# First batch: 48 of 64 value rows on TensorE, two tiles ahead of the remaining indices; gate's layer norm on ScalarE and VectorE

## The diff under test

In the first batch TensorE filters value rows 0 to 47 (before: all 64) and VectorE rows 48 to 63. TensorE filters the top four groups of values before the queries are projected. VectorE's query filter is split in another way around the transposes. VectorE leaves `points(0)` after slot 34, takes tiles 0 and 1, and then does the rest of it; the slots of the other batches stay behind the tiles they stood behind. In the gate layer ScalarE normalizes all tiles in five of eight rounds and tiles 14 to 31 in the other three, and VectorE the rest, with `lrt` and `shift` in two buffers. `chosen` takes the peak from `max` of the logits, and ScalarE turns the eight best into their exponentials, so that the second pass by `max` goes.

```diff
@@ norm_moments and norm_scales are token_norm without its last loop, and beside them:
+def norm_scales(dve, step, mv, ve, root, shift, scratch, s_std, s_scale, round_):
+    dve.wait_ge(s_std, round_)
+    inverse_root(dve, step, root, ve, scratch)
+    step(dve.scalar_tensor_tensor(shift, mv[:, :, 0], -1.0, root, ALU.mult, ALU.mult))
+    dve.sem_inc(s_scale, 1)
+def norm_tiles(dve, step, src, dst, mv, root, tiles):
+    for t in range(tiles):
+        ins = dve.tensor_scalar(dst[:, t, :], src[:, t, :], mv[:, t, 0:1], root[:, t:t + 1], ALU.subtract, ALU.mult)
@@ first_layers
-        alone = [("qkv", (f, g), 5 + i) for i, f in enumerate((1, 2, 0)) for g in range(NG)] + [("vf", g, 9) for g in range(NG)]
+        VF = 6
+        alone = [("qkv", (f, g), 4 + f) for f in (1, 2) for g in range(NG)] + [("vf", g, 7) for g in range(NG // 2)]
+        alone += [("qkv", (0, g), 8) for g in range(NG)] + [("vf", g, 9) for g in range(NG // 2, VF)]
@@ VectorE, points(0), slot 7
-                        dve.wait_ge(a_act, 3 * NG + NG // 2)
+                        dve.wait_ge(a_act, taken(pj, after(pj, "vf", NG // 2 - 1)))
                         blocks_of(2, TOP)
-                        filtered_whole(0, q_img, TOP)
+                        filtered_whole(2, v_img0, (VF * 8, H))
+                        dve.wait_ge(a_act, taken(pj, after(pj, "qkv", (0, NG - 1))))
+                        filtered_whole(0, q_img, TOP, 0, 7)
+                        dve.wait_ge(a_act, taken(pj, after(pj, "vf", VF - 1)))
+                        blocks_of(2, BOTTOM)
+                        filtered_whole(0, q_img, TOP, 7, TAPS)
                         margin(0, Y).then_inc(a_qtop, 1)
-                        dve.wait_ge(a_act, 4 * NG)
-                        blocks_of(2, BOTTOM)
-                        filtered_whole(0, q_img, BOTTOM, 0, 3)
+                        filtered_whole(0, q_img, BOTTOM, 0, 4)
...
-                        filtered_whole(0, q_img, BOTTOM, 3, TAPS)
+                        filtered_whole(0, q_img, BOTTOM, 4, TAPS)
@@ VectorE, the tiles
-            whole(points(0))
+            first = points(0)
+            for _ in range(35):
+                next(first)
             side = sides(points, linear)
             for t in range(TILES):
...
+                if t == 1:
+                    whole(first)
                 next(side)
                 next(side)
@@ gate_layer
+        OWN = {("one", 0): 14, ("two", 2): 14, ("two", 3): 14}
@@ TensorE
                     if kind == "u":
                         pe.wait_ge(s_one, b + 1)
+                        pe.wait_ge(s_scaled_tiles, ROUND["one", b])
...
@@ ScalarE
+            def normal(kind, b):
+                k = ROUND[kind, b]
+                act.wait_ge(s_scale, k)
+                to = fresh[:, :, :] if kind == "one" else unit[:, b % 2, :, :]
+                for t in range(OWN.get((kind, b), 0), NT):
+                    ins = act.activation(to[:, t, :], toks[:, b, t, :], ACT.Identity, bias=shift[k % 2][:, t:t + 1], scale=lrt[k % 2][:, t:t + 1])
+                ins.then_inc(s_scaled_tiles, 1)
             def exponent(pair):
                 act.wait_ge(s_peak, pair + 1)
+                act.activation(best[:, :], top[:, :], ACT.Exp, bias=peak[:, :])
...
+                if g == 0 and kind in ("u", "u2"):
+                    normal("one" if kind == "u" else "two", b)
@@ VectorE
             def chosen(pair):
...
-                step(dve.tensor_reduce(peak[:, :], logit, AX, ALU.max))
-                step(dve.tensor_scalar(peak[:, :], peak[:, :], -1.0, None, ALU.mult))
+                step(dve.max(top[:, :], logit))
+                step(dve.tensor_scalar(peak[:, :], top[:, 0:1], -1.0, None, ALU.mult))
                 dve.sem_inc(s_peak, 1)
                 dve.wait_ge(s_exp, pair + 1)
-                step(dve.max(top[:, :], logit))
                 dve.wait_ge(s_job, AT["u", 3, NG - 1] + 1)
-                step(dve.match_replace(rest, top[:, :], logit, 0.0))
+                step(dve.match_replace(rest, best[:, :], logit, 0.0))
```

More of the change, by code:

```diff
@@ L115, in token_norm, with norm_moments @@
     step(ins)
+def norm_moments(dve, step, src, stats, mv, ve, eps, s_var):
+    for t in range(NT):
+        ins = dve.bn_stats(stats[:, t, :], src[:, t, :])
+    step(ins)
+    for t in range(NT):
+        ins = dve.bn_aggr(mv[:, t, :], stats[:, t, :])
+    step(ins)
+    step(dve.tensor_scalar(ve, mv[:, :, 1], eps, None, ALU.add))
+    dve.sem_inc(s_var, 1)
+def norm_scales(dve, step, mv, ve, root, shift, scratch, s_std, s_scale, round_):
[6 more added lines that the diff above has]
+        ins = dve.tensor_scalar(dst[:, t, :], src[:, t, :], mv[:, t, 0:1], root[:, t:t + 1], ALU.subtract, ALU.mult)
+    if tiles:
+        step(ins)
 def first_layers(nc, A, x, x_chan, records, meta, mid, out):
@@ L342, in jobbed @@
         def jobbed(b):
-            return b * PJ + (NG if b else 0)
+            return b * PJ + (VF if b else 0)
         def acted(b):
-            return b * PA + (NG if b else 0)
+            return b * PA + (VF if b else 0)
         def loaded(b):
@@ L611, in points @@
                                 pe.wait_ge(a_diag, TAPS)
-                            pe.wait_ge(a_act, 2 * NG if at == NG - 1 else NG + at + 2)
+                            pe.wait_ge(a_act, NG + at + 2)
                             for t in range(TAPS):
@@ L1201, in gate_layer @@
         lve = st.sb("lve", [P, NT])
-        lrt = st.sb("lrt", [P, NT])
+        lrt = [st.sb(f"lrt{i}", [P, NT]) for i in range(2)]
+        shift = [st.sb(f"shift{i}", [P, NT]) for i in range(2)]
+        best = st.sb("best", [P, 8])
         lsc = st.sb("lsc", [P, NT])
@@ L1214, in gate_layer @@
         s_std = st.sem("std")
+        s_scale = st.sem("scale")
+        s_scaled_tiles = st.sem("scaled_tiles")
         s_one = st.sem("one")
@@ L1279, in _ @@
                         pe.wait_ge(s_one, b + 1)
+                        pe.wait_ge(s_scaled_tiles, ROUND["one", b])
                     if kind == "u2":
                         pe.wait_ge(s_two, b + 1)
+                        pe.wait_ge(s_scaled_tiles, ROUND["two", b])
                     if kind in ("k", "log"):
@@ L1325, in root @@
                 act.wait_ge(s_var, k)
-                act.activation(lrt[:, :], lve[:, :], ACT.Sqrt).then_inc(s_std, 1)
+                act.activation(lrt[k % 2][:, :], lve[:, :], ACT.Sqrt).then_inc(s_std, 1)
+            def normal(kind, b):
[5 more added lines that the diff above has]
+                ins.then_inc(s_scaled_tiles, 1)
             def exponent(pair):
                 act.wait_ge(s_peak, pair + 1)
+                act.activation(best[:, :], top[:, :], ACT.Exp, bias=peak[:, :])
                 act.activation(picks[:, pair, :], picks[:, pair, :], ACT.Exp, bias=peak[:, :], accum_out=total[:, :]).then_inc(s_exp, 1)
@@ L1370, in _, with normal @@
             step = Chain(dve, s_dve, s_gate[3])
-            def normal(b, src, dst, kind, done):
-                token_norm(dve, step, s_gate[3], src, dst, lst, lmv, lve[:, :], lrt[:, :], lsc[:, :], 1e-5, s_var, s_std, ROUND[kind, b])
+            def normal(b, dst, kind, done):
+                k, src = ROUND[kind, b], toks[:, b, :, :]
+                norm_moments(dve, step, src, lst, lmv, lve[:, :], 1e-5, s_var)
+                if k >= 3:
+                    dve.wait_ge(s_scaled_tiles, k - 2)
+                norm_scales(dve, step, lmv, lve[:, :], lrt[k % 2][:, :], shift[k % 2][:, :], lsc[:, :], s_std, s_scale, k)
+                norm_tiles(dve, step, src, dst, lmv, lrt[k % 2], OWN.get((kind, b), 0))
                 dve.sem_inc(done, 1)
@@ L1377, in one @@
                 dve.wait_ge(s_x[b], 32)
-                normal(b, toks[:, b, :, :], fresh[:, :, :], "one", s_one)
+                normal(b, fresh[:, :, :], "one", s_one)
             def two(b):
@@ L1382, in two @@
                     dve.wait_ge(s_pool, 2)
-                normal(b, toks[:, b, :, :], unit[:, b % 2, :, :], "two", s_two)
+                normal(b, unit[:, b % 2, :, :], "two", s_two)
             def values(b):
```

## The program it belongs to

```python
# layer 0, per batch
qkv = conv2d(qkv(group_norm(x)), w_dw, padding=1, groups=3 * c) + b_dw     # 3x3, one filter per channel
off = conv1x1(pconv(q_img, pconv_off_w[i]), w_off[i], b_off[i])            # where to sample, 36 points a token
k_list.append(deform_sample(kv[0, :, i], off, mask, dil, dil * PAD))       # gathers 4 corners, bilinear weights
v_list.append(deform_sample(kv[1, :, i], off, mask, dil, dil * PAD))
attn = softmax(einsum('bgnc,bgckn->bgnk', qf, ks_)); out = einsum('bgnk,bgckn->bgnc', attn, vs_)
# layer 2
t = t + _L2_attn_ref(_ln_t(t), ...)        # q * sum over tokens of k * v
logits = einsum('bsd,ed->bse', _ln_t(t), gate_w) + gate_b
vals, idx = top_k(softmax(logits, axis=tokens), 8)                         # 8 tokens for each of 64 experts
```

## Baseline

| | us |
|---|---|
| time before, median of 3 runs | 8813.99 (8812.15 to 8825.7) |
| the profiled execution's own time | 8822.34 |
| its span | 8820.4 |
| VectorE busy | 5713.4 (65%) |
| GpSimd busy | 4481.9 (51%) |
| TensorE matmul busy | 2883.9 (33%) |
| ScalarE busy | 1441.3 (16%) |
| gathers of the first layers, L547, x4608 | 4420.3 busy, 1527.9 idle before |
| first layers end | about 6161 from the start |
| `gate_layer` | about 6161 to 6558 |

### One profiled run, no edit

How to read it: one execution, slowest core, us unless ns; L and a number is a source line. 1 busy time by engine, 2 the same in 40 slices (tenths; PEclk the granted TensorE clock), 3 DMA queues, 4 the chain that set the end, 5 groups by cost and what they waited for, 6 DMA issues and landing times. The chain is left out here.

```text
span 8820.4 us, 105514 instructions
## 1 busy us (share of the span) xinstructions
PE 2883.9 (33%) x41056; PEld 2136.5 (24%) x41056; DVE 5713.4 (65%) x6547; ACT 1441.3 (16%) x3368; POOL 4481.9 (51%) x4757
## 2 busy tenths in 40 slices
PE   5011001110011101110011001102554777999997
PEld 2000000000001100000011001102333665888884
DVE  6687876878666567878556665665744764555553
ACT  1000000000010000000010001002221333444442
POOL 3777777777777777777777777770000000000000
PEclk8555555555555555555555555556877888999998
DMA  4544364444633343434633343331225233222225
GB/s 102 131 119 121 107 157 127 118 121 120 161 111 111 112 128 111 128 111 120 161 112 111 110 131 112 111 107 42 40 93 166 72 91 82 68 65 67 65 67 190
DMA packets 819969, 965.49 MB, mean 109 GB/s; under 512 B 281588, under 2 KB 640616, under 8 KB 814952
## 3 DMA queue, kind: packets, MB, share of 16 engines
q0 software_dynamic: 221184, 604.27, 22.9%
q1 hardware_dynamic: 569352, 319.94, 14.7%
q10 hardware_dynamic: 29024, 35.26, 1.1%
HBM read 797.09 MB, written 155.62 MB: 108 GB/s over the span
## 5 line engine op out<-in xcount | busy, mean ns | idle before, releaser
L547 POOL DMA_INDIRECT l_rec<-records,l_row x4608 | 4420.3, 959 | 1527.9 <-issue 1400.9
L1134 DVE TENSOR_TENSOR l_rec<-l_rec,l_psv 128x4608 f32<-128x4608 f32 x128 | 634.1, 4954 | 1516.3 <-DMA l_rec<-records,l_row 1515.8
L707 PE MATMUL l_pso<-l_wo,l_att_c 128*128 128x128 f32 x256 | 101.8, 501 | 4461.4 <-DVE l_att_t L1152 4452.0
L707 PEld LDWEIGHTS l_pso<-l_wo,l_att_c 128*128 128x128 f32 x256 | 64.1, 311 | 4525.1 <-DVE l_att_t L1152 4515.3
L2408 DVE COPY l3p_mix<-l3p_ps 128x512 f32<-128x512 f32 x1024 | 659.9, 686 | 576.7 <-PE l3p_ps L2284 576.7
L1152 DVE TENSOR_REDUCE l_att_t<-l_rec 128x128 f32<-128x4608 f32 x128 | 1004.3, 7846 | 4.4
L816 ACT ACTIVATE l_prob<-l_score,l_low 128x9 f32<-128x9 f32 x512 | 148.0, 291 | 5241.7 <-DVE l_low L1138 5241.7
L2370 ACT ACTIVATE l3p_mix<-l3p_ps 128x512 f32<-128x512 f32 x1024 | 557.0, 596 | 663.9 <-PE l3p_ps L2284 663.9
L1135 DVE TENSOR_REDUCE l_psv<-l_rec 128x144 f32<-128x4608 f32 x128 | 635.0, 4961 | 4.4
L1150 DVE TENSOR_TENSOR l_rec<-l_rec,l_psv 128x4608 f32<-128x4608 f32 x128 | 634.0, 4953 | 4.5
L2245 POOL COPY l3p_four<-l3p_fil 128x128 f32 (+1 forms) x64 | 18.6, 291 | 1199.4 <-PE l3p_psm L2337 1198.3
(11 more groups left out here) (359 smaller groups left out, 5444.1 us busy)
## 6 DMA issues: line engine op xcount, KB each, us to landing
l_rec<-records,l_row POOLq DMA_INDIRECT x4608, 2.7
l2b_w<-l_w SPq DMA_DIRECT2D x32, 1024.0 KB, 11.0
records<-l_area SPq DMA_DIRECT2D x48, 512.0 KB, 9.7
l_row<-meta SPq DMA_DIRECT2D x124, 154.0 KB, 2.4
l_x_hat<-l3a_xout ACTq DMA_DIRECT2D x32, 512.0 KB, 3.6
l3p_xin<-l_x_hat SPq DMA_DIRECT2D x128, 128.0 KB, 3.1
l_y_raw<-l3p_yr SPq DMA_DIRECT2D x64, 256.0 KB, 3.4
l3p_yin<-l_y_raw SPq DMA_DIRECT2D x128, 128.0 KB, 2.9
```

The costliest lines, as they stand in the source:

```text
L547: pool.indirect_dma_start(out=rec[:, r, c % HT, :], out_offset=None, in_=records[b].rearrange("r c d -> r (c d)"), in_offset=bass.Indirect ...
L707: pe.matmul(ps_p, att_c[:, :], wo0_s[:, :], start=True, stop=True).then_inc(s_proj, 1)
L1134: step(dve.tensor_tensor(keys, keys, asked.broadcast_to([P, GROUPS, TAPS * CORNERS, HC]), ALU.mult))
```

## Forecast, written ahead of the run

GpSimd's back-to-back gathers, about 45 us a tile, were taken to bound the first layers' stage nearly to its end. Sum: 8814 + 57 (first batch) - 47 (gate) = 8824 us, range 8788 to 8845.

## Measured

Run time went up by 0.53%.

The changed kernel takes 8863.52 us (median of 8 runs, 8860.35 to 8870.49) against 8816.72 us for the kernel before on the same chips (8 runs). The ratio is 1.0053 with a 95% interval of 1.0042 to 1.0064: 46.8 us slower. The forecast was 8824 us with a range of 8788 to 8845, so the time lies above the range.

What follows compares the result with a forecast made beforehand.

Steps and rivals of the forecast that it cites:

- Tile 2's gathers start 16 us earlier, but batch 1's load comes behind tile 1, and tile 4's gathers start 57 us later.: First layers, first batch: tile 2's gathers start near 237 us, but x_chan lands near 371, so tile 4's start 57 us later.
- TensorE's smaller share of the value filter and the earlier store of the records win little.: First batch: both win little, since the first rows still hang on the query top; no size given.
- The gate gains 47 us.: Layer 2's gate: 28 us from five normalizations, 4 from each of three, plus two MAX8 passes; about 47 us in all.
- Two passes of 4.43 us over the logits go away, and most of that is gained; it is a part of the 47 us.: Layer 2's gate: two MAX8 passes of 4.43 us go away, with some slack at the end, within about 47 us.
- The other way that was named, 8751 us: First batch: x_chan's wait fits under tiles 2 and 3, keeping 16 us and the gate's 47; faster by over 0.2% had 0.20.

## Looking back

### Why the forecast was too low: the first batch as forecast, a ScalarE tile priced at half

**Main cause of the slowdown.** After tile 1, VectorE waits for the load of `x_chan` for batch 1. SyncE issues that load behind the store of batch 0's indices and behind the edges of three batches, and the change had moved the index work behind tile 1. VectorE stood for 70.5 us, the record buffer stayed full, and the gathers of tile 4 started at 401.4 us instead of 343.2. From there on gathers bound the stage at 45 us a tile, so the delay reached its end: the gate began 56.0 us later. With all index work ahead of tile 0 again, the time went from 46.8 us above the kernel before to 3.8 us below it. With the new order kept, and only the edges and the load issued ahead of the wait for the indices, VectorE's wait was 0.15 us and the time 6.8 us below the kernel before.

**The prediction, step by step.**

- *Tile 2's gathers start 16 us earlier, but batch 1's load comes behind tile 1, and tile 4's gathers start 57 us later.* The mechanism held, and the 57 us measured 58.2 us at tile 4's gathers and 56.0 us at the gate. The index store was forecast near 295 us and came at 296.7, the load near 371 and it was there at 367.1, tile 4's gathers at 400 to 405 and they started at 401.4. That the size fits to 1 us is in part luck. The forecast's own times, 371 for the load, 7.5 us for the moments of batch 1 and 26.9 us for tile 2, add up to 405.4, which is 62 us and not 57. The load then came 70.4 us behind the store and not 76.5: the two transfers of `x_chan` landed 10.6 us after their issue (median) and took 17.8 us before, where gathers held 40.8% of the DMA engines' time between 275 and 305 us; now GpSimd stood still beside them. That this is the reason is not shown. The 16 us of tile 2 were too many: it was 11.0 us. Before, GpSimd was free for tile 2 at 244.6 us, only 8.65 us ahead of its start at 253.2; now it starts at 242.2, as tile 1's gathers begin 3.3 us later but take 45.9 us instead of 51.5, with less index work beside them.
- *TensorE's smaller share of the value filter and the earlier store of the records win little.* It held: with the order of before and the new filter, tile 4's gathers start at 344.1 us against 343.2. The first gathers start 2 to 3 us later than before, as now the first rows hold them and not the records.
- *The gate gains 47 us.* This step failed: it gained 14.2 us. Its chain was sound and its price wrong. ScalarE was taken to do a tile of 128x128 in about 0.2 us, from a row of plain copies with no operand for each partition. The normalization has a bias and a scale with a value for each partition and takes 0.385 us a tile, 12.4 us for 32, longer than the 8.3 us that VectorE had needed for the same work. With the scale left out a tile took 0.292 us and the gate 329.0 us; with both left out 0.200 us and 318.1 us, 48.4 us under the kernel before. So price and term belong together, and at the price it assumed the forecast of 47 us would have held. The Trainium skill, page "ScalarE: Activation LUTs", section "What ACT_TABLE_LOAD costs", gives an ACTIVATE with immediate scale and bias 186 ns plus 0.833 ns an element, about 93 ns more for each pointer operand of [128, 1], and an overlap of about 93 ns between neighbours. The traces agree: 293, 388 and 479 ns for 128 columns with none, one and two such operands, and 0.200, 0.292 and 0.385 us from one to the next.
- *Two passes of 4.43 us over the logits go away, and most of that is gained; it is a part of the 47 us.* Half of it held. The second pass was gained (25.9 us before and 21.5 us after, from the first pass over the logits to the last step of `chosen`). The first was not (24.5 and 24.0 us): VectorE now waits 7.8 us for the exponentials, before 3.9, since ScalarE is still busy with copies that stand behind a normalization. This loss too goes with the price of a ScalarE tile: with the normalization replaced by plain copies the first took 20.3 us and the second 21.6.
- *The other way that was named, 8751 us: the wait for the load fits under tiles 2 and 3, and the 16 us are kept.* It fell: tile 2 can't start before the wait is over, as the slot that needs the load stands ahead of it in VectorE's program. And where the wait was gone, with the load issued ahead, the head start was not kept either: tile 2's gathers started 10.6 us earlier than in the kernel before, tile 4's 4.0 us, and the gate 0.7 us.

The forecast of 8824 us was 39.5 us too low. 32.8 of them are the gate's term (47 forecast, 14.2 measured), and 2.7 are the kernel before, which took 8816.7 us on the same chips and not 8814; the first batch goes 1.0 us the other way, and 5.0 us are left. In the profiles they lie behind the gate, which takes 2261 us there in the kernel before and 2264 to 2275 us in the changed kernel and all six others, with and without the new gate, in code that is the same. Of the changed kernel's 5.3 us, 4.4 have been lost when GpSimd begins with layer 3 (800.3 us after the gate before, 804.7 after the change, 803.1 to 806.3 in the others). What makes that difference stays open; there is one profile of the kernel before to compare with.

### What to carry to other kernels

Before work is moved behind another step, look at everything that other engines have queued behind its result, not only at the result's first reader: here SyncE's queue held a load of another batch behind the store of the indices. Where one engine can run ahead by two buffers and no more, a wait in a side job of the other stalls both once the two buffers are full: here VectorE waited 70.5 us, and GpSimd stood for 62.8 of them. And price an instruction by a row with the same kinds of operands, as here two operands with a value for each partition took a tile of 128 columns from 0.200 to 0.385 us. A move to an idle engine pays only if the new stretch is shorter than the old one where both lie on the path.

### What the runs showed of the hardware

GpSimd's indirect DMAs took longer to issue while VectorE ran three-operand instructions that read two tiles from SBUF. VectorE in the changed kernel, with five such steps of 128x2048, and GpSimd beside them and just after:

```profile
145.75 11.90 DVE L916 SCALAR_TENSOR_TENSOR l_area<-l_area,l_wd 128x2048 f32<-128x2048 f32 x5 [0.16 <-DVE l_row L1027]
```

```profile
151.60 2.09 POOL L577 DMA_INDIRECT l_rec<-records,l_row  x1 [0.30 <-issue]
154.00 2.08 POOL L577 DMA_INDIRECT l_rec<-records,l_row  x1 [0.30 <-issue]
156.39 2.08 POOL L577 DMA_INDIRECT l_rec<-records,l_row  x1 [0.31 <-issue]
158.77 0.95 POOL L577 DMA_INDIRECT l_rec<-records,l_row  x1 [0.30 <-issue]
```

One takes 2.08 us there and 0.95 us afterwards. It stays at 0.95 us while VectorE multiplies records by a tile in PSUM, and also beside the same three-operand instruction on 128x512 whose second tile is in PSUM (64 gathers up to 900 us). The Trainium skill, page "GPSIMD Engine Reference", section "1. Specifications", says that GpSimd shares its SBUF interfaces with VectorE and that they contend when a VectorE instruction has two SBUF inputs or runs in a 2-port performance mode. The trace agrees, with the numbers above, but not for every instruction: beside the index work's steps of 128x1008 with two inputs in SBUF most gathers took 1.55 to 1.87 us, and three took 0.95.
